# Token pieces turned whole, rows begun with high halves, and the edges of the MLP loop rebuilt, in an eight-core float32 network

## What was changed

Tokens: pieces 1 and 2 are turned whole from their normalized rows, as piece 0 is, and split behind it into high and low halves; only piece 3 is still turned in two halves. Piece 1 is turned between the parts of the token matrix. Rows: row product (K, 0) runs the terms with the matrix's high half first, and the product with `xsum` stands behind the rows of Q. Factors: both column factors come from one VectorE instruction (`cols`), and the key total is made on GpSimd. MLP: the gate half of chunk n + 2 waits for `act_done` of n alone, the up half for `hid_lo`; ScalarE splits off the last high half of `w2` behind the loop, and GpSimd instead of VectorE makes both low halves of `w2`. The PSUM banks of weights and fronts are other ones.

The diff without the declarations and the one-line changes that follow from them:

```diff
@@ -298,14 +298,18 @@
         def weights_bank(i):
-            return (O0, 2, O1)[i]
-        def halves_bank(F, part):
-            return ((T1, 3), (0, 1), (3, O1))[F - 1][part]
+            return (O1, O0, T0)[i]
+        def front_bank(F):
+            return (O0, O1)[F - FB] if F in (FB, FB + 1) else 1 if F == 2 else T0 + F % 2
+        def halves_bank(part):
+            return (3, O1)[part]
...
-            return 1 if F == 0 else F
+            return F + 1 if F < 3 else F
@@ -464,14 +468,15 @@
                 pe.wait_ge(S["f_xn"], norms_to(F))
-                turn_piece(T0 + F % 2, xn[:, F % 2]).then_inc(S["f_turned"], 1)
-            def front_halves(F):
+                turn_piece(front_bank(F), normed(F) if F < FB else xn[:, F % 2]).then_inc(S["f_turned"], 1)
+            def last_halves():
+                F = 3
                 for part in range(2):
...
                         for t in range(PT):
-                            last = pe.transpose(chunks_of(halves_bank(F, part))[:, k, t * P:(t + 1) * P],
+                            last = pe.transpose(chunks_of(halves_bank(part))[:, k, t * P:(t + 1) * P],
                                                 xg[:, F * PT + t, part, k * P:(k + 1) * P].bitcast(F32), ident[:])
@@ -516,23 +521,33 @@
                 cols = slice(m * P, (m + 1) * P)
+                if (i, m) == (K, 0):
+                    dst = rows_of(i)[:, m, 0:GA]
+                    for k in range(KC):
+                        pe.wait_ge(S["gm_hi"], k + 1)
+                        pe.matmul(dst, wah[:, i, k, cols], gramh[:, k, :], start=k == 0, stop=False)
+                        pe.matmul(dst, wal[:, i, k, cols], gramh[:, k, :], start=False, stop=False)
+                    for k in range(KC):
+                        pe.wait_ge(S["gm_lo"], k + 1)
+                        last = pe.matmul(dst, wah[:, i, k, cols], graml[:, k, :], start=False, stop=k == KC - 1)
+                    last.then_inc(S["rows"], 1)
+                    return
                 for k in range(KC):
-                    if (i, m) == (K, 0):
-                        pe.wait_ge(S["gm_lo"], k + 1)
                     last = product(rows_of(i)[:, m, 0:GA], [(wah[:, i, k, cols], wal[:, i, k, cols],
...
-            def project(p):
+            def project(p, chunks=(0, 1)):
                 w = slice(p % 2 * PW, (p % 2 + 1) * PW)
                 g = p // 2
-                for m in range(KC):
+                for m in chunks:
                     cols = slice(m * P, (m + 1) * P)
...
                                     for k in range(KC)])
-                last.then_inc(S["proj"], 1)
+                if m == KC - 1:
+                    last.then_inc(S["proj"], 1)
@@ -546,46 +561,47 @@
             gram_low(1)
+            front(1)
+            gram_high(2)
+            gram_low(2)
+            gram_high(3)
+            gram_low(3)
             turn_weights(Q)
-            gram_high(2)
-            gram_high(3)
-            gram_low(2)
-            gram_low(3)
+            pe.wait_ge(S["f_lo"], 1)
             turn_weights(V)
-            pe.wait_ge(S["gm_hi"], 1)
+            pe.wait_ge(S["wa_lo"], 1)
+            rows(K, 0)
+            rows(K, 1)
+            pe.wait_ge(S["wa_lo"], 2)
+            pe.wait_ge(S["gm_hi"], 3)
+            rows(Q, 0)
+            rows(Q, 1)
+            pe.wait_ge(S["dot"], 2)
+            pe.wait_ge(S["wv_raw"], 16)
             for m in range(KC):
                 for k in range(KC):
-                    last = pe.matmul(ps[:, 3, GA + m:GA + m + 1], waraw[:, V, k, m * P:(m + 1) * P], xsum[:, k:k + 1],
+                    last = pe.matmul(ps[:, 2, GA + m:GA + m + 1], waraw[:, V, k, m * P:(m + 1) * P], xsum[:, k:k + 1],
                                      start=k == 0, stop=k == KC - 1)
-            last.then_inc(S["gram"], 1)
-            pe.wait_ge(S["wa_lo"], 1)
-            pe.wait_ge(S["wt_made"], 1)
-            rows(K, 0)
-            pe.wait_ge(S["col_step"], 1)
-            rows(K, 1)
-            pe.wait_ge(S["wa_lo"], 2)
-            rows(Q, 0)
-            rows(Q, 1)
+            last.then_inc(S["bias_dot"], 1)
             pe.wait_ge(S["wt_made"], 3)
-            pe.wait_ge(S["f_lo"], 1)
             project(0)
-            pe.wait_ge(S["dot"], 4)
-            front_halves(1)
+            pe.wait_ge(S["dot"], 6)
+            front(2)
             attention_turn(0)
+            pe.wait_ge(S["col_step"], 2)
             pe.wait_ge(S["f_lo"], 2)
-            pe.wait_ge(S["f_hi"], 2)
             project(1)
-            pe.wait_ge(S["dot"], 6)
-            front_halves(2)
+            last_halves()
+            pe.wait_ge(S["f_lo"], 3)
+            project(2, (0,))
             attention_turn(1)
-            front_halves(3)
-            pe.wait_ge(S["f_lo"], 3)
-            project(2)
+            project(2, (1,))
             pe.wait_ge(S["f_lo"], 4)
+            project(3)
+            front(FB)
             pe.wait_ge(S["u_added"], 1)
-            front(FB)
-            project(3)
+            attention_turn(2)
@@ -614,25 +630,26 @@
+            gate_half, up_half = ((0, "pre_ready"),), ((1, "up_ready"),)
             pe.wait_ge(S["f_lo"], FB + 1)
-            pe.wait_ge(S["scaled_act"], 3)
             mlp_pre(0, first, False)
             pe.wait_ge(S["scaled_act"], 4)
-            mlp_pre(1, first, False, ((0, ""),))
+            mlp_pre(1, first, False, gate_half)
+            front(FB + 1)
+            mlp_pre(1, first, False, up_half)
             pe.wait_ge(S["u_added"], 2)
-            front(FB + 1)
-            mlp_pre(1, first, False, ((1, ""),))
-            attention_turn(2)
+            attention_turn(3)
             pe.wait_ge(S["f_lo"], FB + 2)
...
             mlp_pre(1, rest)
-            attention_turn(3)
             for n in range(NG * FC):
-                pe.wait_ge(S["hid_lo"], n + 1)
                 if n + 2 == FC:
...
                 if n + 2 < NG * FC:
-                    mlp_pre(n + 2)
+                    pe.wait_ge(S["act_done"], n + 1)
+                    mlp_pre(n + 2, halves=gate_half)
+                    pe.wait_ge(S["hid_lo"], n + 1)
+                    mlp_pre(n + 2, halves=up_half)
                 pe.wait_ge(S["hid_hi"], n + 1)
@@ -909,12 +926,11 @@
-            def front_halves(F):
-                p = F % 4
-                act.wait_ge(S["f_turned"], F + 1)
+            def last_halves():
+                act.wait_ge(S["f_turned"], 4)
+                act.wait_ge(S["f_lo"], 3)
                 for part, dst in ((0, xh), (1, xl)):
-                    last = act.activation(dst[p // 2][:, :, p % 2 * PW:(p % 2 + 1) * PW],
-                                          chunks_of(halves_bank(F, part)), ACT.Copy)
+                    last = act.activation(dst[1][:, :, PW:GW], chunks_of(halves_bank(part)), ACT.Copy)
                     if part == 0:
@@ -932,44 +948,43 @@
                 tokens_hi(p)
+            front(0)
             tokens_hi(3)
...
             act.activation(wah[:, K], waraw[:, K], ACT.Copy).then_inc(S["wa_hi"], 1)
-            weights_turned(K, 1)
+            front(1)
+            pack(0)
             act.wait_ge(S["wq_raw"], 16)
             act.activation(wah[:, Q], waraw[:, Q], ACT.Copy).then_inc(S["wa_hi"], 1)
-            front(0)
-            pack(0)
             act.wait_ge(S["gram"], 1)
+            act.activation(gramh[:, 0, :], ps[:, 0, 0:GA], ACT.Copy).then_inc(S["gm_hi"], 1)
+            act.activation(gramh[:, 1, :], ps[:, 1, 0:GA], ACT.Copy).then_inc(S["gm_hi"], 1)
+            weights_turned(K, 1)
+            act.wait_ge(S["gm_lo"], 2)
             act.activation(xsum[:], ps[:, 0:2, D:D + 1].rearrange("p m c -> p (m c)"), ACT.Copy) \
                 .then_inc(S["gm_hi"], 1)
-            act.activation(gramh[:, 0, :], ps[:, 0, 0:GA], ACT.Copy).then_inc(S["gm_hi"], 1)
-            act.activation(gramh[:, 1, :], ps[:, 1, 0:GA], ACT.Copy).then_inc(S["gm_hi"], 1)
             weights_turned(V, 3)
...
             pack(2)
-            act.wait_ge(S["col_step"], 8)
+            act.wait_ge(S["col_step"], 7)
             act.wait_ge(S["proj"], 1)
             scale(0, 0).then_inc(S["scaled_act"], 1)
-            act.wait_ge(S["f_turned"], 2)
-            act.activation(xh[0][:, :, PW:GW], chunks_of(halves_bank(1, 0)), ACT.Copy).then_inc(S["f_hi"], 1)
+            front(2)
             act.wait_ge(S["proj"], 2)
...
             scale(1, 1).then_inc(S["scaled_act"], 1)
-            act.wait_ge(S["f_lo"], 2)
-            front_halves(2)
-            front_halves(3)
+            last_halves()
             dequant_hi(1)
...
             scale(2, 0)
+            scale(2, 1).then_inc(S["scaled_act"], 1)
             front(FB)
-            scale(2, 1).then_inc(S["scaled_act"], 1)
-            pack(3)
             act.wait_ge(S["proj"], 4)
...
             scale(3, 1).then_inc(S["scaled_act"], 1)
+            pack(3)
             front(FB + 1)
@@ -1014,8 +1029,7 @@
```

(71 more changed lines are left out.)

## What the kernel has to compute

```python
# layer 1, x is (4, 1024, 256)
q, k, v = jnp.split(x @ W + b, 3, axis=-1)
kn = k / jnp.linalg.norm(k, axis=1, keepdims=True)      # norm over the sequence, for each column
kv = jnp.sum(kn * v, axis=1, keepdims=True)
out = q / jnp.linalg.norm(q, axis=1, keepdims=True) * kv
# layer 2: weights are 4-bit codes times block scales, 256 -> 2048 -> 256
out = (gelu(x @ Wg.T) * (x @ Wu.T)) @ Wd.T
# layer 3: linear attention with relu(q), relu(k) and silu(u)
# layer 4: 8 experts of 176 units, the best 2 of them weighted for each token
```

## The kernel as it stood

| | us |
|---|---|
| time, median of 3 runs (lowest to highest) | 250.13 (248.79 to 250.82) |
| profiled execution, its own time | 249.07 |
| its span on the slowest core | 247.3 |
| TensorE (PE) busy | 236.8 (96%) |
| VectorE (DVE) busy | 167.3 (68%) |
| ScalarE (ACT) busy | 121.9 (49%) |
| GpSimd (POOL) busy | 99.7 (40%) |
| PE busy, 0 to 7 us / 7 to 15 us / 15 to 20.5 us | 5.65 / 7.75 / 5.50 |
| PE busy, 20.5 to 28.5 us / 28.5 to 39 us | 7.12 / 9.76 |
| PE busy, 39 to 160 us | 121.0 |
| PE busy, 160 to 170 us / 170 to 180 us | 9.40 / 10.00 |

### Its profile

The page is one execution under the profiler, slowest core; times in us unless marked ns, Lnnn a source line. Parts: engine busy times, 40 slices in busy tenths (PEclk is TensorE's granted clock), DMA queues, the critical chain, the costliest instruction groups (busy, mean ns, idle before and its releaser), DMA issues.

```text
span 247.3 us, 4231 instructions; the slowest of 8 cores (246.3 to 247.3 us)
## 1 busy us (share of the span) xinstructions
PE 236.8 (96%) x1501; PEld 210.2 (85%) x1501; DVE 167.3 (68%) x415; ACT 121.9 (49%) x229; POOL 99.7 (40%) x146
## 2 busy tenths in 40 slices
PE   8998999999999999999999999999999879999993
PEld 6898898888888889888888988888888748999992
DVE  4768957889988964318773433338975786657955
ACT  2964855555656334241721434454443753557423
POOL 3676887878697900003480002800310232710003
PEclk9999999999999999999999999999999999999998
DMA  6962213333230015000000069920000000000002
GB/s 167 220 180 66 65 36 94 98 97 114 84 106 18 0 19 195 0 0 3 0 0 0 3 216 135 118 12 0 0 3 0 0 0 5 0 3 0 0 3 85
DMA packets 11093, 13.25 MB, mean 54 GB/s; under 512 B 3360, under 2 KB 9792, under 8 KB 10944
## 3 DMA queue, kind: packets, MB, share of 16 engines
q1 hardware_dynamic: 11072, 12.98, 22.0%
HBM read 12.45 MB, written 0.52 MB: 52 GB/s over the span
## 4 chain that ended last, share of the span: by engine, by line
PE 72%; DVE 8%; DMA 5%; issue 4%; SPq 4%; POOL 3%; ACT 2%; DVEq 0%; POOLq 0%
PE ps L444 22%; PE ps L446 21%; PE ps L445 21%; DMA w2raw<-w 4%; SPq L416 4%; PE ps L460 2%; DMA x<-x_in 1%; PE ps L663 1%; PE ps L500 1%; PE ps L492 1%; DVE ps L1360 1%; DVE hl L1364 1%; PE ps L502 1%; ACT hh L989 1%; PE ps L709 1%
## 5 line engine op out<-in xcount | busy, mean ns | idle before, releaser
L444 PE MATMUL ps<-xl,wfh 128*128 128x512 f32 (+1 forms) x136 | 52.8, 388 | 0.7 <-DVE xl L1169 0.4
L446 PE MATMUL ps<-xh,wfl 128*128 128x512 f32 (+1 forms) x136 | 51.9, 381 | 0.0
L445 PE MATMUL ps<-xh,wfh 128*128 128x512 f32 (+1 forms) x136 | 51.6, 379 | 0.0
L989 ACT ACTIVATE hh<-ps 128x512 fp32r<-128x512 f32 x32 | 19.2, 599 | 42.5 <-DVE ps L1360 42.5
L444 PE MATMUL ps<-wfl,hh 128*128 128x256 f32 x128 | 36.2, 283 | 0.6 <-DVE hl L1364 0.6
L1360 DVE TENSOR_TENSOR ps<-hid,ps 128x512 f32<-128x512 f32 x32 | 22.0, 686 | 21.7 <-PE ps L446 12.4
L446 PE MATMUL ps<-wfh,hl 128*128 128x256 f32 x128 | 36.2, 283 | 0.0
L445 PE MATMUL ps<-wfh,hh 128*128 128x256 f32 x128 | 36.1, 282 | 0.0
L1723 POOL TENSOR_TENSOR weight<-code,sc 128x384 f32<-128x384 fp8e4 x32 | 31.1, 990 | 4.5 <-DVE code L1224 4.5
L1364 DVE TENSOR_TENSOR hl<-ps,hh 128x512 fp32r<-128x512 f32 x32 | 22.0, 688 | 15.1 <-ACT hh L989 15.1
L446 PEld LDWEIGHTS ps<-xh,wfl 128*128 128x128 f32 x136 | 25.5, 188 | 5.5
(11 more groups left out here) (258 smaller groups left out, 563.3 us busy)
## 6 DMA issues: line engine op xcount, KB each, us to landing
pk<-packed SPq DMA_DIRECT2D x16, 192.0 KB, 2.4
sc<-scales SPq DMA_DIRECT2D x16, 192.0 KB
w1raw<-w SPq DMA_DIRECT2D x1, 1408.0 KB, 9.0
x<-x_in SPq DMA_DIRECT2D x4, 256.0 KB, 3.8
wcraw<-wl SPq DMA_DIRECT2D x1, 1024.0 KB, 6.3
waraw<-wqkv SPq DMA_DIRECT2D x3, 256.0 KB, 5.1
w2raw<-w SPq DMA_DIRECT2D x4, 128.0 KB, 8.9
out<-x SPq DMA_DIRECT2D x4, 128.0 KB, 1.8
```

The source lines that it names most:

```text
L444: pe.matmul(dst, ah, bl, start=start and k == 0, stop=False, skip_group_check=not group_check)
L445: pe.matmul(dst, ah, bh, start=False, stop=False, skip_group_check=not group_check)
L446: last = pe.matmul(dst, al, bh, start=False, stop=stop and k == n - 1, skip_group_check=not group_check)
L989: act.activation(hh[n % SLOTS][:], ps[:, par * 2 + 1, :], ACT.Copy).then_inc(S["hid_hi"], 1)
```

## Expected

TensorE, busy for almost the whole span, was taken as the bound, so its own instructions and few idle stretches counted. Terms -1.0 - 0.4 - 0.3 + 0.7 - 0.6 = -1.6 us gave 248.5 us, range 246.9 to 250.4 us.

## On the chip

Change in run time: +0.47%.

| | before | after |
|---|---|---|
| time, median (lowest) of 21 runs each, us | 249.13 (248.72) | 250.53 (248.92) |
| ratio, 95% interval | | 1.0047 (1.0031 to 1.0063) |
| profiled execution, time / span of its slowest core, us | 249.07 / 247.3 | 250.77 / 249.0 |
| spans of the other seven cores, us | 246.3 to 247.2 | 246.7 to 247.4 |
| TensorE instructions / busy, us | 1501 / 236.8 | 1493 / 235.6 |

The kernel became 0.5% slower. TensorE has eight instructions fewer and is busy for 1.2 us less. One core of the profiled execution, core 7, spans 1.6 us more than any other. That is the rule: of 160 core spans in 20 runs of the changed kernel, the median is 247.1 us, 27 are 248.2 us or more, and 18 of the 20 runs have at least one such late core. The time is that of the slowest core.

The account below looks back on a forecast made before the run.

Parts of the forecast that it names:

- Eight transposes go, 1.0 us.: Token pieces 1 and 2: turned once, eight of their sixteen transposes go, about 1.0 us less TensorE time.
- The factors should be ready before the projection ends; I take back 0.4 us.: Before the first attention turn: dots start about 0.9 us earlier; of TensorE's 0.64 us wait for the scaled query, 0.4 goes.
- The entry waits grow and give back 0.7 us.: MLP entry: VectorE/GpSimd chain moves up only 0.4 us, TensorE's queue shortens about 1.4 us; waits grow, costing about 0.7 us.
- The gate half fills a wait of 0.3 us.: MLP entry: the gate half fills the last of the waits for low halves, saving 0.3 us.
- At the MLP's end 0.6 us goes.: TensorE's 0.60 us wait for the last hidden low half goes, since splitting the second expert matrix moves behind.
- the way to the other side: MLP end: GpSimd's split ends near 173, about 1 us after the update's reciprocal root is wanted; time could be 251.0 us.

## Looking back

### Why the prediction was wrong

The forecast was 1.6 us less, to 248.5 us from a median of 250.13 us over three runs; measured was 1.4 us more, 250.53 against 249.13 us over 21 runs each, a ratio of 1.0047 (1.0031 to 1.0063).

**Main cause: late cores.** In nearly every run of the changed kernel some core spans about 1.7 us more than the others, and the slowest core is the time. At the start of the MLP loop, VectorE's split of one weight step and GpSimd's dequantization of the next start within 0.2 us of each other, and whoever is second stands. When GpSimd is first, by 0.06 us on the traced late core, VectorE's split takes 1.64 instead of 0.95 us, a later instruction of VectorE on the weight codes 1.91 instead of 0.26 us, and TensorE loses 1.7 us in two rounds. That happened on 27 of 160 core spans, but with eight cores it was in 18 of 20 runs. With one wait added, GpSimd behind VectorE's split, none of 80 core spans was above 248.0 us and the kernel took 249.35 us, a ratio of 1.0006 (0.9990 to 1.0023) to the kernel before. The prediction had no term for this: it summed one core's chain and never asked how far the cores of a run lie apart. The kernel before has such spans too (10 of 328, not traced). Why they are more frequent after the change stays open; with GpSimd's wait for the column factors put back alone they were 2 of 72 and the kernel took 248.81 us, a ratio of 0.9994 (0.9967 to 1.0021), and with the old loop order alone they were 3 of 64; no run says why.

The rest is why an ordinary core (the median over all core spans), 246.7 us before and 247.1 us after, gained nothing:

- **"Eight transposes go, 1.0 us."** Right as work, wrong as time: TensorE is busy 1.2 us less. From the first attention turn to the first down product an ordinary core (core 5 of the traced execution) is 1.02 us faster, but with the old loop order put back alone this stretch takes 19.60 to 19.63 us on the eight cores, exactly as in the kernel before. Fewer transposes alone gave nothing there; the gain came only with the gate half that runs in the wait.
- **"The factors should be ready before the projection ends; I take back 0.4 us."** This step failed. From the first turned piece to the first attention turn, core 5 takes 0.94 us more, for two reasons of the same kind. The prediction read the added freedom of GpSimd (it no longer waits for the factors) as harmless; its weight split then ran into the factor chain and stretched two instructions from 0.16 to 0.60 and 0.66 us. With that wait alone put back, ordinary cores were at 246.4 us and TensorE's wait for the scaled query fell from 0.85 to 0.36 us. And the codes of the first step, moved ahead of the low halves of the token matrix, stood behind GpSimd's split of the projection weights, so the row products took 3.55 to 4.32 us instead of 2.95. Put back behind them, in a kernel that also had GpSimd's waits for the factors and for VectorE's split, the rows took 3.0 us, ordinary cores 245.6 us, and the kernel 247.84 us.
- **"The entry waits grow and give back 0.7 us."** Right in kind, too small: one wait went from 0.17 to 1.09 us on core 5. The way from the first attention turn to the first MLP product is a chain over VectorE and GpSimd of 8.47 us before and 8.56 us after, although TensorE has eight transposes fewer to do from there to the first down product. With the old loop order the waits returned all of the 1.0 us.
- **"The gate half fills a wait of 0.3 us."** Right, and worth more than that: with fewer transposes the wait for the hidden low half is 0.80 us in the old loop order instead of 0.34 us in the kernel before, and with that order the changed kernel's ordinary cores span 1.0 us more.
- **"At the MLP's end 0.6 us goes."** The wait went, but it was on the slowest core only; the other seven had none. In its place every core waits 0.53 us for the first state product, because GpSimd splits the expert matrix until after the update's reciprocal roots are wanted, and the stretch is 0.70 us longer. This is the mechanism that the prediction named as the way to the other side. It put the delay at about 1 us, where its own rows give 0.4 us (173.1 against the old start at 172.72 us), did not say how its 251.0 us adds up, and gave the delay no place in the sum. With the split put back, beside the same two waits of GpSimd, the wait was gone on all eight cores and ordinary cores went from 246.4 to 245.7 us.

What both engines do to each other is in the Trainium skill, "SBUF — State Buffer", section "Who interferes with whom": the two share a pair of ports under an exclusive lock, which a VectorE instruction needs in a two-port mode, or with two inputs in SBUF where the GpSimd instruction reads SBUF, and "the other **fully blocks** (not throttle)". The traces agree: the stretched code instruction on the late core ends at 47.61 us, 0.12 us after the GpSimd split that started 0.07 us ahead of it, as if it had stood until that was done.

### What to carry to other kernels

Work moved to, or released on, GpSimd has to be checked against every VectorE instruction that can fall beside it, not only against its own slack; where one order is cheap and the other not, fix it with a wait, even if that wait looks useless. On several cores read every core's span and waits before and after: a wait on the slowest core alone is not what a change removes, and a stall of 1.7 us that hits one core in six cost 1.2 us of the median time (250.53 against 249.35 us with the order fixed). A shorter instruction list on TensorE is worth nothing in a stretch whose length a chain over other engines sets, as in the 19.6 us here, unless other work of TensorE is moved into the waits that it leaves.

### What the runs showed of the hardware that I had not expected

- A VectorE instruction of two elements per partition went from 0.16 to 0.60 us beside a GpSimd subtraction of 256 elements per partition: even the smallest instructions are held up.
- In a gap between two GpSimd instructions VectorE sometimes gets in and sometimes not: the same code instruction, arriving about 1.1 us after the start of the same pair of GpSimd instructions, took 0.69 us or 0.95 us. With GpSimd's wait for VectorE's split in place, where both outcomes cost nothing, the short form stood on 5 of 32 traced cores; without it, on 1 of 24 (three variants of the changed kernel), the late one. In the kernel before the instruction arrived 1.15 us after that start and took 0.88 or 0.89 us on all eight cores. Whether this shift of some 0.06 us makes the short form more frequent is not shown.
- A listed wait of TensorE costs more than it says: 0.53 us listed in front of the first state product, 0.7 us of span back when it went; 0.8 us listed in the old loop order, 1.0 us of span. Matmuls in a row overlap by about 0.16 us, and a wait takes that too.
